# One-hot routing rows: 64 comparisons with a per-partition scalar in place of 7 broadcast operations

### Which function is being tuned?

```python
def _L0_ffn_ref(x, gate_w, expert_w, expert_b):
    logits = jnp.einsum('td,ed->te', xf, gate_w)            # [2048, 8]
    top_w, top_i = jax.lax.top_k(logits, 2)
    top_w = jax.nn.softmax(top_w.astype(jnp.float32), axis=-1).astype(x.dtype)
    gates = jnp.zeros((T, logits.shape[-1]), dtype=x.dtype)
    gates = gates.at[jnp.arange(T)[:, None], top_i].set(top_w)
    y = jnp.einsum('td,edo->eto', xf, expert_w) + expert_b[:, None, :]
    return jnp.einsum('te,eto->to', gates, y)

x = hidden_states                                            # (2, 1024, 512)
x = x + 0.5 * _L0_ffn_ref(_layernorm(x), gate_w, expert_w, expert_b)
x = x + _L0_attn_ref(_layernorm(x), W_in, ...)               # state-space mixer
x = x + 0.5 * _L0_ffn_ref(_layernorm(x), gate_w, expert_w, expert_b)
```

### What was edited?

The tensor `hot_tile` and the 16-bit copy of the token numbers are gone. Each row of `hot_high` is made by one scalar operation (compare with the tile number, times the token number), each row of `hot_low` by one scalar comparison; both scalars are per-partition columns in 32 bits, for which `slot_part` becomes a 32-bit tensor. 64 instructions a mixture stand where 7 stood. The semaphores are raised at the same points: after each 16 high rows and each 8 low rows.

```diff
--- before.py
+++ after.py
@@ -140,7 +140,6 @@
         par = sb("par", [P, NPAR, NG * CT])
         parb = sb("parb", [P, NPARB, BC_TILES])
         iota16 = sb("iota16", [P, P], F16)
-        token16 = sb("token16", [P, NT], F16)
         ones16 = sb("ones16", [P, P], F16)
         earlier16 = sb("earlier16", [P, P], F16)
         not_first = sb("not_first", [P, NE * NT])
@@ -262,7 +261,7 @@
                 self.eb = sb("eb", [P, NE * D])
 
                 self.slot_part_i = sb("slot_part_i", [P, 2, 2, NT], U32)
-                self.slot_part = sb("slot_part", [P, 2, 2, NT], F16)
+                self.slot_part = sb("slot_part", [P, 2, 2, NT])
                 self.table = sb("table", [P, MAX_SLOT_TILES], U32)
                 self.place = sb("place", [P, MAX_SLOT_TILES], U32)
                 self.total = sb("total", [P, 2, NE])
@@ -291,7 +290,6 @@
 
                 with ExitStack() as early:
                     self.hot_low = sb("hot_low", [P, 2 * NT, P], F16, early)
-                    self.hot_tile = sb("hot_tile", [P, 2 * NT, MAX_SLOT_TILES], F16, early)
                     self.hot_high = sb("hot_high", [P, 2 * NT, MAX_SLOT_TILES], F16, early)
                     self.past = sb("past", [P, MAX_SLOT_TILES, NE], F32, early)
                     self.taken = sb("taken", [P, 3, MAX_SLOT_TILES], F32, early)
@@ -569,7 +567,6 @@
             dve.wait_ge(masks_made, 1)
             if m is mixes[0]:
                 st.did(nc.vector.tensor_copy(iota16[:], iota_p[:]))
-                st.did(nc.vector.tensor_copy(token16[:], token_id[:]))
                 st.did(nc.vector.tensor_copy(ones16[:], ones[:]))
                 st.then(nc.vector.tensor_tensor(earlier16[:], le[:], ident[:], ALU.subtract))
                 st.did(nc.vector.tensor_tensor(earlier16[:], earlier16[:], ones[:], ALU.subtract))
@@ -636,16 +633,16 @@
                 dve.wait_ge(nm.stored[h], nm.at(8 * NQ, 8 * NQ))
             st.then(nc.vector.tensor_copy(m.slot_part[:], m.slot_part_i[:]))
             tile = m.slot_part[:, 1, :, :].rearrange("p j t -> p (j t)")
-            st.then(nc.vector.tensor_tensor(m.hot_tile[:], iota16[:, None, 0:MAX_SLOT_TILES].to_broadcast([P, 2 * NT, MAX_SLOT_TILES]),
-                                            tile[:, :, None].to_broadcast([P, 2 * NT, MAX_SLOT_TILES]), ALU.is_equal))
-            for j in range(2):
-                hot = slice(j * NT, (j + 1) * NT)
-                nc.vector.tensor_tensor(m.hot_high[:, hot, :], m.hot_tile[:, hot, :],
-                                        token16[:, :, None].to_broadcast([P, NT, MAX_SLOT_TILES]), ALU.mult).then_inc(m.high_ready, 1)
             low = m.slot_part[:, 0, :, :].rearrange("p j t -> p (j t)")
-            for n in range(0, 2 * NT, HOT):
-                nc.vector.tensor_tensor(m.hot_low[:, n:n + HOT, :], iota16[:, None, :].to_broadcast([P, HOT, P]),
-                                        low[:, n:n + HOT, None].to_broadcast([P, HOT, P]), ALU.is_equal).then_inc(m.low_ready, 1)
+            for n in range(2 * NT):
+                ins = nc.vector.tensor_scalar(m.hot_high[:, n, :], iota16[:, 0:MAX_SLOT_TILES], tile[:, n:n + 1], token_id[:, n % NT:n % NT + 1],
+                                              ALU.is_equal, ALU.mult)
+                if n % NT == NT - 1:
+                    ins.then_inc(m.high_ready, 1)
+            for n in range(2 * NT):
+                ins = nc.vector.tensor_scalar(m.hot_low[:, n, :], iota16[:], low[:, n:n + 1], None, ALU.is_equal)
+                if n % HOT == HOT - 1:
+                    ins.then_inc(m.low_ready, 1)
 
             st.then(nc.vector.tensor_tensor(m.past[:], tile_start[:, :, None].to_broadcast([P, MAX_SLOT_TILES, NE]),
                                             m.bounds[:, None, 1:1 + NE].to_broadcast([P, MAX_SLOT_TILES, NE]), ALU.is_ge))
```

### What does the profiler show before the change?

One profiled execution on the slowest core, in us unless ns is written; L12 is line 12 of the kernel. 1 busy time (PEld: TensorE's weight loads), 2 busy tenths in 40 slices (PEclk: granted clock), 3 DMA queues, 4 the chain that ended last, 5 costly groups with the idle time before them and its releaser, 6 DMA issues. The chain is left out here.

```text
span 1421.8 us, 26048 instructions
## 1 busy us (share of the span) xinstructions
PE 1180.3 (83%) x7619; PEld 972.2 (68%) x7620; DVE 1039.2 (73%) x1632; ACT 532.0 (37%) x1200; POOL 331.0 (23%) x315
## 2 busy tenths in 40 slices
PE   5757993189579999999999899999999977589980
PEld 5646883167458777777777787777777767568870
DVE  6652334997778999899989889998898865533336
ACT  2401110156744545545444535454544431111110
POOL 1044661350011111111121111111111113046640
PEclk9999997599779999999999899999999985579995
DMA  9469446215572432543334325324434206934449
GB/s 358 178 265 402 166 162 219 93 45 178 150 212 78 119 89 70 120 110 70 111 88 101 87 70 129 86 72 114 107 76 114 62 1 266 384 112 164 164 136 354
DMA packets 111937, 209.17 MB, mean 147 GB/s; under 512 B 13710, under 2 KB 40954, under 8 KB 107542
## 3 DMA queue, kind: packets, MB, share of 16 engines
q1 hardware_dynamic: 96832, 150.86, 34.6%
q0 software_dynamic: 14784, 57.68, 11.4%
q10 hardware_dynamic: 278, 0.10, 0.0%
HBM read 145.67 MB, written 62.91 MB: 147 GB/s over the span
## 5 line engine op out<-in xcount | busy, mean ns | idle before, releaser
L1035 PE MATMUL bank<-xn_hi,w_hi 128*128 128x512 f32 x512 | 207.9, 406 | 12.8 <-DVE w_lo L1294 12.8
L1035 PE MATMUL bank<-xn_lo,w_hi 128*128 128x512 f32 x512 | 200.8, 392 | 0.0
L1035 PE MATMUL bank<-xn_hi,w_lo 128*128 128x512 f32 x512 | 200.8, 392 | 0.0
L1116 PE MATMUL bank<-wo_hi,y_both 128*128 128x512 f32 x512 | 178.0, 420 | 0.0
L692 DVE TENSOR_TENSOR mix_y_sb<-bank,mix_eb 128x512 f32<-128x512 f32 x78 | 53.9, 691 | 169.4 <-issue 97.6
L1312 DVE SCALAR_TENSOR_TENSOR x_c<-x_raw,par,x_c 128x512 f32<-128x512 f32 x192 | 168.5, 892 | 10.6
L1334 DVE TENSOR_TENSOR_SCAN wts<-a_flat,ident 128x512 f32<-128x512 f32 x128 | 152.3, 1211 | 4.7 <-DMA a_flat<-a_rows 4.7
L1450 POOL TENSOR_TENSOR z_c<-z_c 128x512 f32<-128x512 f32 x32 | 48.5, 1516 | 431.5 <-ACT z_c L1254 431.5
L533 ACT CAST mix_xg_T_hi<-bank 128x512 fp32r<-128x512 f32 x78 | 45.8, 587 | 259.9 <-PE bank L471 259.9
L480 PE MATMUL bank<-mix_w_hi,mix_xg_T_hi 128*128 x312 | 131.2, 421 | 11.4 <-issue 11.4
L1386 DVE SCALAR_TENSOR_TENSOR xres<-bank,rs_grp,xres 128x512 f32<-128x512 f32 x128 | 91.2, 745 | 48.7 <-PE bank L1116 25.6
(11 more groups left out here) (239 smaller groups left out, 2162.4 us busy)
## 6 DMA issues: line engine op xcount, KB each, us to landing
a_flat<-a_rows SPq DMA_DIRECT2D x128, 256.0 KB, 3.7
mix_w_raw<-pair_rows SPq DMA_DIRECT2D x16, 1024.0 KB, 12.9
w_raw<-in_L_attn_W_in_dram SPq DMA_DIRECT2D x36, 256.0 KB, 3.7
mix_w_raw<-in_L_ffn_expert_w_dram SPq DMA_DIRECT2D x8, 1024.0 KB, 11.6
xn_rows<-mix_xn SPq DMA_DIRECT2D x8, 1024.0 KB, 13.9
w_parts_hi<-mix_w_hi SPq DMA_DIRECT2D x8, 1024.0 KB, 19.4
w_parts_lo<-mix_w_lo SPq DMA_DIRECT2D x8, 1024.0 KB, 22.0
g_rows<-g_stage SPq DMA_DIRECT2D x16, 512.0 KB, 3.2
```

The source lines that it names most:

```text
L1035: last = nc.tensor.matmul(banks[i % 2][:], w_grp[pw][:, i, k, :], xn[px][:, k, b.tb * BLK:(b.tb + 1) * BLK], start=(k == 0 and n == 0), st ...
L1116: last = nc.tensor.matmul(out_banks_of[i][:], y_part[py][:, j, i * P:(i + 1) * P], wo[pw][:, j, :], start=(j == 0 and n == 0), stop=(j == ...
```

### How fast was the old version?

| what | value |
|---|---|
| median of 3 runs | 1418.7 us (1416.38 to 1423.32) |
| profiled execution | 1423.64 us, span 1421.8 us |
| mean granted TensorE clock | 0.908 |
| PE / DVE / ACT / POOL busy | 1180.3 / 1039.2 / 532.0 / 331.0 us |

### What was expected?

VectorE was taken to bound the routing stage of both expert layers: 12.5 to 14.1 us of new rows for 7.6 us removed, about 5 us lost a layer, 10 us both, giving 1428.5 us, between 1422 and 1433.5 us.

### Faster or slower?

The edit cost 0.57% of the run time.

| | before | changed |
|---|---|---|
| median of 20 runs each | 1418.33 us | 1426.34 us |
| lowest to highest | 1416.33 to 1425.71 us | 1422.32 to 1435.06 us |
| profiled execution | 1423.64 us, span 1421.8 us | 1426.73 us, span 1424.9 us |
| VectorE busy, instructions | 1039.2 us, 1632 | 1045.9 us, 1745 |

The kernel became slower: ratio 1.0057, 95% interval 1.0042 to 1.0072, 8.0 us by the medians.

The account below looks back on a forecast made before the run.

Parts of the forecast that it names:

- the stretch counts in full, in both mixtures: One-hot rows on VectorE, both expert layers: every added microsecond lengthens the kernel; about 5 us a layer, 10 us both.
- leaves out 14: Experiment's rival, high rows made twice: added VectorE time partly hidden, 14 us more than before (1.010); no chance given.
- TensorE's short products behind the rows: Routing stage of both expert layers: TensorE's 32 short products stay behind VectorE and add nothing.
- per-partition scalars cost some 58 ns each: New one-hot rows on VectorE: some 58 ns for each per-partition scalar, not hidden by overlap with the neighbouring instruction.
- strongest way to the other side: One-hot rows: scalars' fetch hidden, four columns at a time; 64 at 0.10 us take 6.4 us, kernel near 1416.5 us; faster 0.06.
- The sizes: One-hot rows, per layer: 12.5 to 14.1 us added for 7.6 us removed, a loss of about 5 us.
- the high row: One-hot row of 39 columns, two per-partition scalars: 80 + 115 + 20 to 40 = 0.22 to 0.24 us; 7.0 to 7.5 us for 32.
- The low row: One-hot row of 128 columns, one per-partition scalar: 80 + 58 + 33 to 67 = 0.17 to 0.20 us; 5.5 to 6.6 us for 32.
- the 0.5% that the prediction drew as its border: Whole kernel's time: faster 0.06, within 0.5% 0.26, slower 0.68.
- the columns go faster in the new rows than in the broadcast operations: One-hot rows on VectorE: columns put at 20 to 40 ns per 39-column row, 33 to 67 ns per 128-column row.
- moved tensors: Experiments' rival, whole kernel: moved tensors and code elsewhere made the difference; high rows alone 0 to 3 us more; no chance given.

### Why was the prediction right?

**The main cause.** The kernel became 8.0 us slower (ratio 1.0057) because the stretch of VectorE that makes the one-hot rows grew from 7.48 to 11.60 us in each of the two mixtures, 8.2 us in all, and TensorE's expert products begin that much later. Nothing that could be measured hides it: additions to this stretch of 21.0 and 29.5 us in both mixtures made the two mixtures 20.3 and 29.4 us longer. Five sixths of the growth by the change are the rows of 39 columns: 32 of them take 6.4 us where three broadcast operations took 2.9 us. A scalar operation costs 70 ns from start to start before any column is counted, and 60 ns more for each per-partition scalar (a scalar operand that has its own value in each of the 128 partitions); with two of them a row of 39 columns costs 199 ns, of which the columns themselves are 10 ns.

**That the stretch counts in full, in both mixtures: right.** The prediction said that in the second mixture the rows start when a store lands and delay the gather, and in the first that VectorE goes on to the weights' low parts, for which TensorE waits. The first expert product of the first mixture came 4.12 us later behind the start of the stretch, as long as the stretch had grown, and that of the second 4.62 us later. With the rows of 39 columns made twice, 6.4 us a mixture on top of the change, the kernel was 1.0157 times as long as the one before (1.0125 to 1.0189), which holds the 21 us added to VectorE and leaves out 14. That TensorE's short products behind the rows add nothing was right too: the last eight took 1.08 us before and 1.09 us after.

**That per-partition scalars cost some 58 ns each and aren't hidden in short operations: right, and it decides the sign.** It was read from 512-column operations (427, 486 and 542 ns) and from four of them in 1.91 us. Short ones behave alike: 80, 140 and 199 ns with none, one and two such scalars on 39 columns. Had all scalars been constants, 64 rows would have taken an estimated 32 x 80 + 32 x 102 = 5.8 us by these prices, below the 7.48 us of before. The prediction's strongest way to the other side, rows at 0.10 us each because the fetch of the scalars is hidden, is thus about the price of rows without per-partition scalars.

The Trainium skill, "VectorE: DVE Perf Modes", section "The TRN2 errata — SBUF-src ops pay a fixed extra latency per instruction", gives a VectorE operation in SBUF 58 cycles plus the columns over the speed-up. By it a row of 128 columns at four a cycle would take an estimated 94 ns and one of 39 columns 71 ns. The 102 and 80 ns measured from start to start with constants are 8 to 9 ns above it; the measured 162 and 199 ns of the rows in this kernel are far above it, for their per-partition scalars come on top. The Trainium skill, "VectorE: DVE Perf Modes", section "Rules for kernel authors", says to "Minimize op *count*". The sign of this change agrees, as 64 instructions in place of 7 took 4.1 us more, but by the estimate of 5.8 us above the same count with constants would have gained.

**The sizes: the loss was put a quarter too high.** The prediction summed 12.5 to 14.1 us of new rows a mixture against 7.6 us removed (7.48 us from start to start), and called the loss about 5 us. That is the low end of its own sum: the difference is 4.9 to 6.5 us, and its middle, 5.7 us in each of two mixtures, would have given about 1430 us. So the forecast came as near as it did partly by luck. The rows took 11.6 us and the loss was 4.1 us. The term that was mis-sized is the high row, put at 220 to 240 ns and measured at 200. Its columns were put at 20 to 40 ns, one or two a cycle, with no reason given; 39 columns took 10 ns and 40 columns the same, so an odd number costs no speed. The fixed part was put at 80 ns and is 70. The low row, put at 170 to 200 ns, measured 162 ns, just below its range, again for the fixed part. That is why 1428.5 us was forecast where 1426.34 us came. The kernel is slower beyond doubt, but whether by more than the 0.5% that the prediction drew as its border isn't settled: the interval of the ratio is 1.0042 to 1.0072.

**That the columns go faster in the new rows than in the broadcast operations: implied by the sum, and more so in the traces.** The prediction put the columns of a row at one to four a cycle and took the removed operations as measured. The broadcast comparisons took 1216 ns for 1024 columns and 1458 for 1248, so (1458 - 1216) / 224 = 1.08 ns a column, in 16 bits; the scalar operations took 0.25 ns a column. The change does buy that factor of four, but a row of 128 columns gains only about 110 ns by it and pays 70 + 60 ns for being an instruction of its own: 162 ns against 142 ns (4.55 us over 32 rows). With the low rows alone changed the stretch grew by 0.66 us a mixture, with the high rows alone by 3.47 us; the kernels' ratios were 1.0017 (0.9999 to 1.0036) and 1.0039 (1.0021 to 1.0056). The Trainium skill, "VectorE: DVE Perf Modes", section "What auto-detection actually checks", gives an operation on two tensors two 16-bit values a cycle if every tensor has a step of 1 or -1. One operand of the broadcast comparison repeats a single value along the row, and its measured 1.08 ns a column, about one a cycle, agrees.

**That moved tensors play a part: not seen.** Operations of the same shape took the same time in both traces (the result addition 692 ns, the token gather 966 and 964 ns, an expert product 395 and 396 ns). The two profiles differ by only 3.1 us, since an untouched stretch of the mixer happened to take 998.6 us in the profile before and 993.9 us in the one after, and 993.0 to 996.8 us in four other kernels. The clock granted to TensorE goes with it in part: its mean over that stretch was 0.90 in the profile before and 0.91 in the other five, and of the 20 executions of the changed kernel the six above 1430 us had a mean of 0.905 to 0.910, the others of 0.910 to 0.914. Why the clock varies between executions stays open.

### What carries over to other kernels?

Before you split one broadcast operation of VectorE into rows, price one row from start to start: here 70 ns, plus 60 ns for each per-partition scalar, plus 0.25 ns for each 16-bit column, against 1.08 ns a column of the broadcast form, where the fixed part is spread over many rows. By these numbers a comparison with one per-partition scalar wins only on rows longer than about 130 / (1.08 - 0.25) = 157 columns (an estimate from these runs; rows longer than 128 weren't tried), and with a constant a row of 128 columns already wins, 102 ns against 142 ns. Look at the narrow rows first: they made 3.5 of the 4.1 us lost in each mixture.

### What did the runs show of the hardware beyond what was expected?

The second per-partition scalar costs as much as the first, 60 ns, even on top of an operation of 80 ns, so none of it is hidden behind the neighbouring instruction. A second arithmetic operation in the same instruction is free (80 ns with and without it). An odd row of 39 16-bit columns costs 199 ns where 40 cost 200, so it loses no speed by being odd.
